# A transformer kernel on eight cores: ScalarE's order in the first two head pairs, and fewer warming matmuls

### What is the reference?

```python
k = einsum('ihd,bpd->biph', W_K, x)          # x is the layer-normed input; q and v likewise
scores = einsum('biph,biqh->biqp', k, q)     # causal mask, then / sqrt(128)
attn = softmax(masked_scores)
z = einsum('biqp,biph->biqh', attn, v)
out = einsum('df,bqf->bqd', W_O, z_flat)
```

### What does the change do?

On ScalarE the high part of the tokens (`ln_hi`) moves from behind all three weight halves of pair 0 to behind the first. The high parts of pair 0's query and key products move in front of the high part of pair 1's first weight half; pair 0's value product stays behind it. TensorE's warming matmuls go from 8 to 3 ahead of the first projection and from 5 to 3 ahead of the first scores. The arithmetic of the result is the same.

```diff
-WARM_LN1, WARM_SCORES, WARM_LN2, WARM_LN3, WARM_LN4 = 8, 5, 1, 1, 2
+WARM_LN1, WARM_SCORES, WARM_LN2, WARM_LN3, WARM_LN4 = 3, 3, 1, 1, 2
...
             act.wait_ge(loaded_ident, 16)
             load_table(ACT.Exp)
-            for which in range(3):
-                w_hi(0, which)
+            w_hi(0, 0)
             ln_hi(0)
+            w_hi(0, 1)
+            w_hi(0, 2)
+            proj_part(0, 0)
+            proj_part(0, 1)
             w_hi(1, 0)
-            for which in range(3):
-                proj_part(0, which)
-                if which < 2:
-                    w_hi(1, which + 1)
+            proj_part(0, 2)
+            w_hi(1, 1)
+            w_hi(1, 2)
             act.wait_ge(cam_arg, 1)
```

### What does the profiler show before the change?

One profiled execution on the slowest core, in us unless ns is written; L12 is line 12 of the kernel. 1 busy time (PEld: TensorE's weight loads), 2 busy tenths in 40 slices (PEclk: granted clock), 3 DMA queues, 4 the chain that ended last, 5 costly groups with the idle time before them and its releaser, 6 DMA issues.

```text
span 135.2 us, 2646 instructions; the slowest of 8 cores (133.4 to 135.2 us)
## 1 busy us (share of the span) xinstructions
PE 126.3 (93%) x891; PEld 108.7 (80%) x891; DVE 92.0 (68%) x298; ACT 89.1 (66%) x242; POOL 80.7 (60%) x89
## 2 busy tenths in 40 slices
PE   5889599989999999999999999989999999899992
PEld 2259298989999999999999979649977976438990
DVE  2543557786878969789787676674659568695641
ACT  3250955899898898888966586665575433798540
POOL 0073795669898778496689239649950796007300
DMA  4899999960799999940200000000000000000001
GB/s 97 197 245 285 363 324 332 332 244 2 242 286 304 324 305 313 365 199 5 78 2 2 5 0 0 0 0 0 5 0 0 0 0 0 0 0 7 0 0 39
DMA packets 4477, 16.57 MB, mean 123 GB/s; under 512 B 624, under 2 KB 1392, under 8 KB 3824
## 3 DMA queue, kind: packets, MB, share of 16 engines
q1 hardware_dynamic: 4464, 16.41, 38.6%
HBM read 16.28 MB, written 0.13 MB: 121 GB/s over the span
## 4 chain that ended last, share of the span: by engine, by line
PE 77%; DMA 7%; DVE 4%; ACT 3%; POOL 3%; SPq 2%; issue 2%; POOLq 0%; DVEq 0%
PE bank_pj L387 24%; PE bank_o L387 12%; DMA qkv_raw<-in_qkv 7%; PE bank_s L387 5%; PE bank_z L387 4%; PE bank_t L466 4%; PE bank_s L455 3%; PE bank_m L387 3%; PE bank_pj L594 3%; PE bank_pj L723 3%; PE bank_z L482 2%; PE bank_pj L523 2%; POOL wqkv_lo L1305 2%; PE bank_z L723 2%; PE bank_m L723 1%
## 5 line engine op out<-in xcount | busy, mean ns | idle before, releaser
L1305 POOL TENSOR_TENSOR wqkv_lo<-qkv_raw,wqkv_hi 128x512 fp32r<-128x512 f32 x24 | 30.4, 1288 | 16.9 <-ACT wqkv_hi L751 9.7
L1325 POOL TENSOR_SCALAR probn<-prob,rinv 128x128 f32<-128x128 f32 (+1 forms) x30 | 12.4, 426 | 10.7 <-DVE rinv L1072 10.6
L387 PE MATMUL bank_pj<-xt_hi,wqkv_hi 128*128 128x256 f32 x64 | 18.7, 300 | 0.0
L751 ACT ACTIVATE wqkv_hi<-qkv_raw 128x512 fp32r<-128x512 f32 x24 | 14.4, 625 | 6.2 <-DMA qkv_raw<-in_qkv 6.2
L805 ACT ACTIVATE prob<-prob,nbias 128x128 f32<-128x128 f32 (+1 forms) x32 | 14.3, 449 | 5.3 <-DVE nbias L1064 5.3
L387 PE MATMUL bank_pj<-xt_hi,wqkv_lo 128*128 128x256 f32 x64 | 17.6, 283 | 0.0
L387 PE MATMUL bank_pj<-xt_lo,wqkv_hi 128*128 128x256 f32 x64 | 17.6, 282 | 0.0
L1064 DVE CUSTOM_DVE_ANT_0 prob<-bank_s,mask_f 128x128 f32<-128x128 f32 (+1 forms) x32 | 10.0, 356 | 4.8 <-PE bank_s L387 4.3
L387 PEld LDWEIGHTS bank_pj<-xt_hi,wqkv_hi 128*128 128x128 f32 x64 | 12.1, 191 | 0.1
L387 PEld LDWEIGHTS bank_pj<-xt_lo,wqkv_hi 128*128 128x128 f32 x64 | 12.0, 191 | 0.0
L387 PEld LDWEIGHTS bank_pj<-xt_hi,wqkv_lo 128*128 128x128 f32 x64 | 12.0, 190 | 0.0
(11 more groups left out here) (284 smaller groups left out, 416.3 us busy)
## 6 DMA issues: line engine op xcount, KB each, us to landing
qkv_raw<-in_qkv SPq DMA_DIRECT2D x7, 768.0 KB, 13.5
q_raw<-in_q SPq DMA_DIRECT2D x2, 1152.0 KB, 10.7
wo_raw<-in_wo SPq DMA_DIRECT2D x8, 256.0 KB, 7.6
ug<-in_ug SPq DMA_DIRECT2D x1, 2048.0 KB, 12.1
l1w<-in_l1w SPq DMA_DIRECT2D x1, 1280.0 KB, 12.1
wd_a<-in_wd SPq DMA_DIRECT2D x1, 1024.0 KB, 14.0
qkv_raw<-in_qkv SPq DMA_DIRECT2D x3, 256.0 KB, 4.6
rows<-in_rows SPq DMA_DIRECT2D x1, 512.0 KB, 13.1
```

Source lines behind the costliest of these rows:

```text
L387: mm = nc.tensor.matmul(dst, lhs, rhs, start=start and n == 0, stop=stop and n == len(pairs) - 1)
L751: return nc.scalar.activation(dst, src, ACT.Copy, **kw)
L1305: return nc.gpsimd.tensor_tensor(dst, src, f32(hi), ALU.subtract)
L1325: a = nc.gpsimd.tensor_scalar(probn[:, u % 2, cs], prob[:, u % 2, cs], rinv[:, u, qt:qt + 1], 1.0, ALU.mult, ALU.mult)
```

### What were the times without the change?

| | |
|---|---|
| median of 3 executions | 136.62 us (136.32 to 150.59) |
| profiled execution | 137.03 us |
| its span, slowest core | 135.2 us (cores 133.4 to 135.2) |
| TensorE (PE) busy | 126.3 us, 93% |
| VectorE (DVE) busy | 92.0 us, 68% |
| ScalarE (ACT) busy | 89.1 us, 66% |
| GpSimd (POOL) busy | 80.7 us, 60% |

### What happened to the run time?

New time over old: 0.9939, so faster.

| | before | after |
|---|---|---|
| median of 8 executions | 136.60 us | 135.82 us |
| ratio, 95% interval | | 0.9939 [0.9916, 0.9963] |
| span of the profiled execution, slowest core | 135.2 us (core 3) | 134.0 us (core 0) |
| arrival: pair 1's first high part starts (slowest core) | 13.71 us | 13.33 us |
| first scores (`bank_s`) start | 16.73 us | 14.04 us |

The kernel is 0.6% faster, about 0.8 us. Comparisons leave out executions in which the cores of a die ran at a lower clock throughout (148.92 and 150.59 us here) or that took over 1.5% longer than the fastest of their kernel; of the last experiment only one is left by that.

What follows compares the result with a forecast made beforehand. TensorE was taken to bind from the first turn on; that turn moving from 20.86 us to about 20.35 us gave 136.62 - 0.5 = 136.1 us, with a range of 135.3 to 137.0 us.

Steps and rivals of the forecast that it cites:

- most of the 2.4 us by which the scores move would be lost again: Before the first turn: scores start at about 14.3 us, but GpSimd's chain lets the turn move only to about 20.35 us.
- From the turn on the order is the old one: After the first turn: unchanged order with TensorE binding, so only the 0.5 us won before it counts.
- an earlier first projection is mostly lost again: At the start: first projection about 0.8 us earlier, mostly lost as the key weight's high part and GpSimd's low half move back.
- TensorE's clock might fall to its lower level in the new idle stretch: Before the first turn: two 1.4 us projection tiles take twice as long, about 138.9 us; slower by over 2% had chance 0.04.

Runs made afterwards that it cites:

- the last experiment: Kernel before with pair 0's query and key copies ahead of pair 1's first weight half, warming 3 and 3, tokens' copy left behind: 138.08 us, one execution.

### Why was the prediction right, and which term was too small?

The main cause of the measured gain is ScalarE's order. In the kernel before, the high part of pair 0's key product (the key copy) stood behind pair 1's first weight half, whose high part started at 13.71 us when the weight had landed, and ran at 15.03 us. The scores waited for it, and the projections of pair 1 and the first turn of probabilities stood behind the scores. With the query and key copies in front, the first turn comes 6.61 us behind the start of that high part instead of 7.15 us, and the third turn, pair 1's first, 13.07 us instead of 13.88 us. That is 0.81 us, as the time fell from 136.60 to 135.82 us (ratio 0.9939 [0.9916, 0.9963], that is by 0.5 to 1.1 us). With the copies moved alone the third turn came as near (13.04 to 13.09 us), but the ratio was 0.9965 [0.9952, 0.9979]. There the first projection, and with it the key copy, came so late that the key copy held up pair 1's weight on six of the eight cores; that this is all of the missing gain is not shown. The rest of the change without the copies gave 1.0084 [1.0061, 1.0106], with TensorE's clock fallen on at least one core in each execution.

In the trace of the kernel before, pair 0's query product was finished near 11.2 us and its copy ran at 14.24 us, right behind the weight that it had nothing to do with. The Trainium skill, Perfetto Trace Analysis, section "Tensor Engine Instruction (MATMUL, LD_WEIGHTS)", says that ScalarE, VectorE and GpSimd take their instructions strictly in order; the trace agrees. The same section of the Trainium skill says that the profiler only estimates the ends of TensorE's instructions; how far off they are no run here shows.

Point by point:

- *That most of the 2.4 us by which the scores move would be lost again, as GpSimd's chain from the arrival stays* (pair 1's three low halves, the output weight's low half, then the normalisation) held. The scores came 2.7 us earlier and the first turn 0.54 us nearer to the arrival (0.5 us predicted); TensorE waits 1.42 us there (1.7 us predicted), ended by the normalisation. Moving the output weight's low half, 1.28 us, behind the normalisation made the changed kernel 1.10 us faster (134.72 us), and the same edit left the kernel before where it was (136.69 us, ratio 1.0021 [1.0002, 1.0039]).
- *"From the turn on the order is the old one"*, with no further gain, is the step that failed: its term was zero and measured 0.27 us (0.81 - 0.54), so that the gain of 0.5 us that was forecast (136.1 us) became 0.8 us (135.82 us). The rows between the first and second turn show where it came from. Pair 1's value product goes into the bank that held pair 1's query product, and must wait until VectorE has copied that out. In the kernel before, core 3, VectorE and then TensorE:

```profile
20.93 0.41 DVE L1044 COPY q_first<-bank_pj 128x256 f32<-128x256 f32 x1
...
21.49 0.36 PE L387 MATMUL bank_pj<-wqkv_hi,xt_hi 128*128 128x256 f32 x1
```

  and in the changed kernel, core 0:

```profile
18.28 0.41 DVE L1046 COPY q_first<-bank_pj 128x256 f32<-128x256 f32 x1
...
20.24 0.36 PE L387 MATMUL bank_pj<-wqkv_hi,xt_hi 128*128 128x256 f32 x1
```

  The value product started 0.63 us behind the turn's start (21.49 - 20.86), 0.15 us after that copy's end; now it starts 0.30 us behind it (20.24 - 19.94), the bank free since 18.69 us, because the copies of pair 1's query product stand behind the first softmax, which came earlier with the scores. The second turn follows 1.82 us behind the first instead of 2.13 us. No waiting bracket shows in the old row; only the distances tell. The changed kernel with the output weight's low half moved behind the normalisation shows the same from core to core. Where VectorE's copy ended 0.47 us behind the turn's start (cores 0, 2 and 5), the value product started 0.62 us and the second turn 2.12 to 2.14 us behind it; with 0.37 us (core 1) it was 0.52 and 2.02 us, with 0.21 us (core 6) 0.36 and 1.86 us; where the copy ended no later than 0.01 us behind it (cores 3, 4 and 7), 0.30 to 0.31 and 1.81 to 1.82 us. No run moved that copy alone.
- *That an earlier first projection is mostly lost again* was half of the matter. Core by core the first projection started 0.8 to 2.6 us earlier than in the kernel before, and not just 0.8 us; and about half of that stayed: against the copies moved alone, the first projection is 1.6 us earlier in the mean of the eight cores (7.98 instead of 9.55 us) and the key copy 0.8 us (11.93 instead of 12.70 us). The sum didn't hang on this, as GpSimd's chain and not the scores set the first turn. But it brings the key copy out of the way before the weight lands: with the copies moved alone pair 1's weight waited for the key copy on six of eight cores, in the whole change on three. How the remaining gain is split between the tokens' copy and the warming is open: with the old warming put back into the whole change the ratio was 0.9948 [0.9933, 0.9962].
- *That TensorE's clock might fall to its lower level in the new idle stretch* did not happen: the granted clock is 1.000 on all cores in the profiled execution of the changed kernel, through 1.00 to 1.42 us of idle time. The danger was real, though its price was put too high. With the tokens' copy and the warming changed but not the order of the query and key copies, one core idled for 2.12 us, its granted clock fell to 0.50, and that kernel took 137.72 us. The fall cost that core 1.17 us, where the prediction had put 2.8 us (two tiles of 1.4 us at half the clock).

### What carries over to other kernels?

An engine that runs in program order should not hold a wait for a distant transfer in front of work whose input is already there; but whatever is put in front must be finished when the transfer lands, or it delays the chain that it was to stay clear of. When a wait is taken away, follow each of the chains that start at the same arrival: the next one let the first turn come only 0.5 us sooner here, and it, not the 2.4 us won upstream, set most of the gain (0.54 of 0.81 us). Here fewer warming matmuls did no harm where the idle stretch that they fill was cut as well; where it wasn't, the clock fell.

### What did the runs show of the hardware that was not expected?

The clock fell on some cores and not on others after nearly the same idle time: in the changed kernel with the query and key copies back behind pair 1's weight, core 3 lost it after 2.12 us, core 4 kept 1.00 after 2.24 us. The level that was granted is half, 0.50, that is 1.2 of 2.4 GHz. The Trainium skill, TensorE: Matmul & The Clock Gate, section "What's actually happening", says that the activity monitor behind the clock gate sets just these two levels and that its observation doesn't start with the kernel but runs freely; the trace agrees with the levels, and two cores that differ at like idle times fit the second, though no run here shows it to be the reason. The loss on core 3 was 1.17 us (pair 1's first turn of probabilities came 15.04 us instead of 13.87 us behind the start of pair 1's first high part), and the kernel's time rose by as much (137.72 us against 136.54 us, the median of the kernel before beside that run).

In one execution of the kernel before, the same 768 KB transfer arrived 2.3 us apart on the eight cores (their first high part started at 11.39 to 13.71 us). The time is the slowest core's, so it is the late arrival that a change must be good for.
